# Moving twelve weight subtractions from VectorE to GpSimd in an attention and FFN kernel

## The chip, the cores and the metric

The kernel runs on the 8 cores of one Trainium2 chip. Every core does the same program on its own batch element, and no core waits for another. The metric is the device time of the slowest core in microseconds (us). The profile is of one execution, and its rows are those of that execution's slowest core, core 3. PE is TensorE's matmul and PEld its weight load, DVE is VectorE, ACT is ScalarE, POOL is GpSimd and SP is SyncE, which issues the transfers.

## The reference

```python
x  = L0_attn_x                                   # (8, 512, 512), one batch element per core
xn = layernorm(x)
# attention: 16 heads of 128, T = 512
q, k, v = (xn @ W.T for W in (Wq, Wk, Wv))       # each split into 16 heads
q, k = rope(q), rope(k)
attn = softmax(where(causal, q @ k.T * scale, -inf))
y    = attn @ v
# FFN with ternary weights: 512 -> 1408 -> 512
hdn = silu((xn @ gate_w.T) * gate_s) * ((xn @ up_w.T) * up_s)
out = x + (y / 3) @ Wo.T + (hdn @ down_w.T) * down_s
```

## The kernel before

Every operand of a matmul is kept as two fp32r parts: a high part (the value as ScalarE's copy rounds it to fp32r) and a low part (what is left of it). A product is the sum of three matmuls: low times high, high times low, high times high. So each weight goes through three steps. SyncE loads a tile of 128x512 (a *unit*) into one of five staging buffers (`w_stage`, L415). ScalarE copies it into the high half of its place in a ring of 18 (`w_ring`, L767). Then GpSimd (L922) or VectorE (L979) subtracts the high part from the staged weight and writes the low half. This last step is called a *split* below. Only after a unit's split does its staging buffer take the unit five places later, and TensorE waits for a unit's split before its first product with that unit.

The 97 units have a fixed order: query and key weights of each head (`q`, `k`), value weights of each group of four heads (`v`, four units), output weights of each group (`o`, four units), and then the FFN's `gate`, `up` and `down`. Each unit has a *point*, a place A, B or C in one of the 16 turns (one turn `s` per head, 0 to 15). A point says where in their programs the engines handle the unit. `lo_engine` says which of the two engines makes its low part.

TensorE's order in turn `s` is: the scores of head `s` (L565, L559), the query and key projections of head `s+1` (L234), the transposes of the probabilities of head `s` (L577), a value projection or a part of the output projection (L234), and the product with the values (L595, `p_y`). In turns 12 to 14 the part between transposes and values is the output projection of group 2, `project_out(2, t)` into `p_o`. It takes the units `o 2 0` to `o 2 3` in that order, three matmuls each, and waits for each one's split at its first matmul.

GpSimd works strictly in this order in every turn:

```python
for s in range(H):
    normalise(s)                       # four row blocks of probabilities, L935
    if s < H - 1:
        times_sin(0, s + 1)            # query of the next head, L940
        times_sin(1, s + 1)            # key of the next head, L940
    for point in (A, B, C):
        for u in lo_units(3 * s + point, "pool"):
            split_w(u)                 # L922
```

`normalise(s)` waits for VectorE's reciprocals of the row sums (L1068), which wait for ScalarE's exponentials (L794). The transposes of turn `s` wait for all four blocks of `normalise(s)`. `times_sin(1, s + 1)` waits for ScalarE's copies of the projected key (L784), so it stands behind the end of the key projection. VectorE makes its units of points A between `times_cos(0, s + 1)` (L1072) and `rope(0, s + 1)` (L1078), and those of point C one turn later, behind the reciprocals. ScalarE copies a turn's units of point C ahead of the next turn's exponentials, and waits for each one's transfer there.

Turn 15, with the first FFN products between its heads' work, and the FFN after it hand out the units in alternation; so does the head of the program.

Of the kernel before, what the change touches and what calls it, by code (L numbers as in the profile page):

```python
# [108 lines left out]
A, B, C = range(3)  # L109
# [62 lines left out]
def units_at(point):  # L172
    return [u for u in range(len(UNITS)) if POINT[u] == point]
# [3 lines left out]
def lo_engine(u):  # L177
    point = POINT[u]
    if u <= SPARE_UNIT:
        return "pool" if u in (0, 1, 3) else "dve"  # L180
    turn = units_at(point).index(u)
    if point < 3 * (H - 1) and point % 3 == C and UNITS[u][0] == "o" and UNITS[u][2] == 0:
        return "dve"
    if point == START or point >= 3 * (H - 1):
        return ("pool", "dve")[turn % 2]
    return "dve" if turn == 0 and point % 3 != B else "pool"


LO_ON = [lo_engine(u) for u in range(len(UNITS))]


# [1105 lines left out]
```

## Time and profile before

| what | value |
|---|---|
| median of 3 runs | 330.21 us (330.0 to 330.78) |
| the profiled execution | 332.32 us |
| its span on core 3, from first to last instruction | 330.6 us |
| spans of the other cores | 327.2 to 328.3 us |
| PE busy | 322.9 us, 98% of the span |
| DVE busy | 222.7 us, 67% |
| ACT busy | 209.8 us, 63% |
| POOL busy | 171.2 us, 52% |
| splits on GpSimd (L922, `w_ring`) | 58, mean 1300 ns |
| splits on VectorE (L979, `w_ring`) | 26, mean 994 ns |

Core 3 is some 3 us longer than the other cores; the rows in the last group below show its head. The profile page cuts the span into 40 slices, and a digit is the busy share of a slice in tenths:

```profile
DVE  5567768569966666759574756688999964661334
POOL 2635674556865353577644545778977541310003
```

GpSimd's work is uneven. It has most of it in turns 3, 4, 7, 8 and 11 to 14, which are the turns with more than two units, and there its digits are mostly 7 to 9.

### The profile page before, as it was taken

How to read it: one execution, taken by the hardware profiler on the slowest of the kernel's cores; microseconds unless marked ns; L12 is line 12 of the kernel's file. 1: busy time of each engine (PE TensorE's matmuls, PEld its weight loads, DVE VectorE, ACT ScalarE, POOL GpSimd, SP SyncE). 2: the span in 40 equal slices, each digit the busy share in tenths (PEclk: the TensorE clock that was granted, in tenths of full speed). 3: DMA queues.
4: the chain of work that ended last, by engine and by line, in shares of the span. 5: the costliest groups of instructions: out<-in, count | busy, mean ns of one | idle time of the engine just before them, and what ended most of it. 6: DMA issues, size and time to landing. Idle time of an engine off the chain costs nothing.

```text
span 330.6 us, 4884 instructions; the slowest of 8 cores (327.2 to 330.6 us)
## 1 busy us (share of the span) xinstructions
PE 322.9 (98%) x1635; PEld 275.4 (83%) x1635; DVE 222.7 (67%) x478; ACT 209.8 (63%) x457; POOL 171.2 (52%) x179
## 2 busy tenths in 40 slices
PE   7899999999999999999999999999999999999994
PEld 6788888888888888888888888888888878878883
DVE  5567768569966666759574756688999964661334
ACT  1467768679857565778474748598888766752220
POOL 2635674556865353577644545778977541310003
PEclk9799999999999999999999999999999999999998
DMA  7922220121641202134402020347446365100003
GB/s 185 258 66 95 97 65 12 54 63 63 161 128 31 66 0 63 34 95 127 129 0 63 4 63 3 114 136 195 130 129 170 98 187 185 32 0 2 0 1 132
DMA packets 15595, 28.41 MB, mean 86 GB/s; under 512 B 1872, under 2 KB 1872, under 8 KB 15568
## 3 DMA queue, kind: packets, MB, share of 16 engines
q1 hardware_dynamic: 15568, 28.07, 29.2%
q8 instruction: 15, 0.25, 0.3%
q14 instruction: 12, 0.10, 0.1%
HBM read 27.01 MB, written 1.05 MB: 85 GB/s over the span
## 4 chain that ended last, share of the span: by engine, by line
PE 83%; issue 11%; DMA 2%; POOL 2%; ACT 1%; POOLq 0%; SPq 0%; DVE 0%; ACTq 0%; DVEq 0%
PE p_v L234 14%; PE p_q L234 14%; PE p_k L234 13%; PE p_o L234 13%; PE p_y L595 9%; PE p_sc L565 8%; PE p_sc L577 5%; DMA w_stage<-in_w 2%; PE p_sc L559 1%; PE p_k L463 1%; PE p_y L234 1%; PE p_q L463 1%; PE p_v L504 1%; PE p_y L504 1%; PE p_sc L234 1%
## 5 line engine op out<-in xcount | busy, mean ns | idle before, releaser
L922 POOL TENSOR_TENSOR w_ring<-w_stage,w_ring 128x512 fp32r<-128x512 f32 x58 | 74.2, 1300 | 54.3 <-ACT w_ring L767 53.6
L940 POOL TENSOR_TENSOR swap<-swap,sin 64x512 f32<-64x512 f32 x32 | 41.2, 1289 | 30.4 <-ACT swap L784 30.3
L767 ACT ACTIVATE w_ring<-w_stage 128x512 fp32r<-128x512 f32 x84 | 48.4, 628 | 9.8 <-DMA w_stage<-in_w 9.5
L935 POOL TENSOR_SCALAR probs<-probs,inv_sum 128x512 f32<-128x512 f32 (+1 forms) x64 | 37.6, 606 | 30.1 <-DVE inv_sum L1068 30.1
L794 ACT ACTIVATE probs<-probs,neg_max 128x512 f32<-128x512 f32 (+1 forms) x64 | 35.2, 553 | 27.0 <-DVE neg_max L1061 27.0
L234 PE MATMUL p_q<-xt,w_ring 128*128 128x512 f32 x204 | 49.6, 391 | 0.0
L234 PE MATMUL p_k<-xt,w_ring 128*128 128x512 f32 x204 | 49.2, 389 | 0.0
L234 PEld LDWEIGHTS p_k<-xt,w_ring 128*128 128x128 f32 x204 | 38.3, 188 | 8.0
L1061 DVE CUSTOM_DVE_ANT_0 probs<-p_sc,mask 128x512 f32<-128x512 f32 (+2 forms) x48 | 24.7, 556 | 28.1 <-PE p_sc L565 28.1
L234 PEld LDWEIGHTS p_q<-xt,w_ring 128*128 128x128 f32 x204 | 37.2, 188 | 7.2
L234 PE MATMUL p_o<-w_ring,y 128*128 128x512 f32 x156 | 38.4, 395 | 0.0
L234 PE MATMUL p_v<-w_ring,xt 128*128 128x512 f32 x144 | 35.9, 398 | 0.0
L595 PEld LDWEIGHTS p_y<-probs_t,v 128*128 128x128 f32 x192 | 31.1, 188 | 3.1
L234 PEld LDWEIGHTS p_o<-w_ring,y 128*128 128x128 f32 x156 | 28.4, 188 | 5.3
L595 PE MATMUL p_y<-probs_t,v 128*128 128x512 f32 (+2 forms) x192 | 32.3, 317 | 0.0
L234 PEld LDWEIGHTS p_v<-w_ring,xt 128*128 128x128 f32 x144 | 26.2, 188 | 5.0
L565 PE MATMUL p_sc<-qk 128*128 128x512 f32 (+2 forms) x144 | 28.2, 340 | 0.0
L565 PEld LDWEIGHTS p_sc<-qk 128*128 128x128 f32 x144 | 24.9, 188 | 2.7
L1082 DVE TENSOR_TENSOR probs_t<-p_sc,probs_t 128x384 fp32r<-128x384 f32 (+1 forms) x48 | 27.0, 589 | 0.0
L979 DVE TENSOR_TENSOR w_ring<-w_stage,w_ring 128x512 fp32r<-128x512 f32 x26 | 25.6, 994 | 0.3 <-ACT w_ring L767 0.3
L802 ACT ACTIVATE probs_t<-p_sc 128x384 fp32r<-128x384 f32 (+1 forms) x48 | 23.5, 535 | 0.6 <-PE p_sc L577 0.2
L1072 DVE TENSOR_TENSOR p_q<-p_q,cos 64x512 f32<-64x512 f32 x16 | 11.0, 690 | 16.3 <-ACT swap L784 16.2
(147 smaller groups left out, 515.2 us busy)
## 6 DMA issues: line engine op xcount, KB each, us to landing
w_stage<-in_w SPq DMA_DIRECT2D x96, 256.0 KB, 2.9
acc<-in_x SPq DMA_DIRECT2D x4, 256.0 KB, 5.1
out<-acc SPq DMA_DIRECT2D x4, 256.0 KB, 2.5
mask<-in_w SPq DMA_DIRECT2D x1, 256.0 KB, 9.1
down_s<-in_down_s SPq DMA_DIRECT2D x1, 256.0 KB, 3.4
cos<-in_const SPq DMA_DIRECT2D x1, 128.0 KB, 7.4
sin<-in_const SPq DMA_DIRECT2D x1, 128.0 KB, 8.9
gu_s<-in_ffns SPq DMA_DIRECT2D x1, 11.0 KB, 3.7
```

The lines of the kernel that those rows point to most:

```text
L234: mm = pe.matmul(out, w(a), x(b), start=start and i == 0, stop=stop and i == len(passes) - 1)
L565: mm = pe.matmul(p_sc[bank][:, at:at + width], qk[:, 0, q_part, i * P:(i + 1) * P], qk[:, 1, k_part, 0:width], start=q_part == LO, stop=k_ ...
L595: mm = pe.matmul(p_y[:, j * P:], v[:, g % 2, v_part, j, h * DH:(h + 1) * DH], probs_t[:, p_part, cols], start=j == first and v_part == LO, ...
L767: nc.scalar.activation(w_part(u, HI), staged(u), ACT.Copy).then_inc(w_hi, 1)
L794: nc.scalar.activation(probs[:, cols], probs[:, cols], ACT.Exp, bias=neg_max[:, r:r + 1], scale=-1.0, accum_out=row_sum[:, r:r + 1]).then_ ...
L802: nc.scalar.activation(probs_t[:, HI, cols], p_sc[bank][:, 0:width], ACT.Copy).then_inc(pt_hi, 1)
L922: nc.gpsimd.tensor_tensor(w_part(u, LO), staged(u), w_part(u, HI).bitcast(F32), ALU.subtract).then_inc(w_lo["pool"], 1)
L935: nc.gpsimd.tensor_scalar(probs[:, cols], probs[:, cols], inv_sum[:, r:r + 1], 1.0, ALU.mult, ALU.mult).then_inc(prob_done, 1)
L940: nc.gpsimd.tensor_tensor(swap[0:2 * ROT, c], swap[0:2 * ROT, c], sin[:], ALU.mult).then_inc(qk_sin[c], 1)
L979: nc.vector.tensor_tensor(w_part(u, LO), staged(u), w_part(u, HI).bitcast(F32), ALU.subtract).then_inc(w_lo["dve"], 1)
L1061: nc.vector.tensor_tensor_reduce(out=probs[:, score_cols(i)], in0=p_sc[bank][:, at:at + width], in1=added, scale=-SCALE, scalar=3.0e38, op ...
L1082: nc.vector.tensor_tensor(to, bank, hi.bitcast(F32), ALU.subtract).then_inc(signal, 1)
```

## The change

`lo_engine` decides by point. Before, between the head and turn 15 the first unit of an A or C point went to VectorE and all others to GpSimd. Now GpSimd makes all of them, but a group's first output unit at point C, which has a line of its own and stays on VectorE.

```diff
     if point == START or point >= 3 * (H - 1):
         return ("pool", "dve")[turn % 2]
-    return "dve" if turn == 0 and point % 3 != B else "pool"
+    return "pool"
```

Twelve units move: `q 5` (turn 3, A), `v 2 3` (3, C), `o 0 1` (4, A), `q 9` (7, A), `v 3 2` (7, C), `o 1 1` (8, A), `o 2 1` (11, C), `o 2 3` (12, A), `o 3 2` (13, A), `gate 1` (13, C), `down 1` (14, A) and `up 3` (14, C). GpSimd's splits per turn go from 4, 4, 4, 4, 4, 5, 5, 5 to 6, 5, 6, 5, 5, 6, 7, 7 in turns 3, 4, 7, 8, 11, 12, 13, 14. The orders of TensorE, ScalarE and SyncE stay as they were, and each wait for a moved unit now counts GpSimd's splits.

GpSimd before, from the multiplications by sine in turn 12 to the splits of turn 13 (`swap` holds the swapped halves of query and key):

```order
95 L940 TENSOR_TENSOR swap<-swap,sin 64x512 x2
96 L922 TENSOR_TENSOR w_ring<-w_stage,w_ring 128x512 x5
97 L935 TENSOR_SCALAR probs<-probs,inv_sum 128x512
98 L935 TENSOR_SCALAR probs<-probs,inv_sum 128x384
99 L935 TENSOR_SCALAR probs<-probs,inv_sum 128x256
100 L935 TENSOR_SCALAR probs<-probs,inv_sum 128x128
101 L940 TENSOR_TENSOR swap<-swap,sin 64x512 x2
102 L922 TENSOR_TENSOR w_ring<-w_stage,w_ring 128x512 x5
```

The same stretch of GpSimd in the changed kernel:

```order
95 L940 TENSOR_TENSOR swap<-swap,sin 64x512 x2
96 L922 TENSOR_TENSOR w_ring<-w_stage,w_ring 128x512 x6
97 L935 TENSOR_SCALAR probs<-probs,inv_sum 128x512
98 L935 TENSOR_SCALAR probs<-probs,inv_sum 128x384
99 L935 TENSOR_SCALAR probs<-probs,inv_sum 128x256
100 L935 TENSOR_SCALAR probs<-probs,inv_sum 128x128
101 L940 TENSOR_TENSOR swap<-swap,sin 64x512 x2
102 L922 TENSOR_TENSOR w_ring<-w_stage,w_ring 128x512 x7
```

In turn 12 `o 2 3` is now the first of the six splits in row 96, behind both multiplications by sine. In turn 13 the seven splits of row 102, with `o 3 2` first and `gate 1` sixth, stand ahead of `normalise(14)`.

VectorE before, around the start of turn 12's second half (the split in row 325 is `o 2 1`, that in row 327 is `o 2 3`):

```order
323 L1068 RECIPROCAL inv_sum<-row_sum 128x2
324 L1106 SCALAR_TENSOR_TENSOR acc<-p_o,acc 128x512
325 L979 TENSOR_TENSOR w_ring<-w_stage,w_ring 128x512
326 L1072 TENSOR_TENSOR p_q<-p_q,cos 64x512
327 L979 TENSOR_TENSOR w_ring<-w_stage,w_ring 128x512
328 L1078 TENSOR_TENSOR p_q<-p_q,swap 64x512
329 L1072 TENSOR_TENSOR p_k<-p_k,cos 64x512
```

The same place on VectorE in the changed kernel:

```order
319 L1068 RECIPROCAL inv_sum<-row_sum 128x2
320 L1106 SCALAR_TENSOR_TENSOR acc<-p_o,acc 128x512
321 L1072 TENSOR_TENSOR p_q<-p_q,cos 64x512
322 L1078 TENSOR_TENSOR p_q<-p_q,swap 64x512
323 L1072 TENSOR_TENSOR p_k<-p_k,cos 64x512
```

Both splits are gone from it, and the rope of the query follows its multiplication by cosine directly.

## Rows read from the trace of the kernel before

**Rows 1.** Busy time by stretch: PE, PEld, DVE, ACT, POOL; clock, DMA share, GB/s.

```profile
24.00:323.00 299.00, 299.00 (x1505) 254.52 (x1505) 206.30 (x445) 199.85 (x440) 157.86 (x160) 1.00 0.27 77
```

**Rows 2.** Timeline of GpSimd, turns 12 and 13: start us, us, what, [idle before].

```profile
216.25 1.29 POOL L940 TENSOR_TENSOR swap<-swap,sin 64x512 f32<-64x512 f32 x1 [1.43 <-ACT swap L784]
217.50 1.29 POOL L922 TENSOR_TENSOR w_ring<-w_stage,w_ring 128x512 fp32r<-128x512 f32 x1
219.56 5.07 POOL L922 TENSOR_TENSOR w_ring<-w_stage,w_ring 128x512 fp32r<-128x512 f32 x4 [0.78 <-ACT w_ring L767]
224.61 2.52 POOL L935 TENSOR_SCALAR probs<-probs,inv_sum 128x512 f32<-128x512 f32 x4
```

**Rows 3.** Timeline of TensorE in turn 12.

```profile
215.79 2.99 PE L234 MATMUL p_o<-w_ring,y 128*128 128x512 f32 x12
218.62 2.02 PE L595 MATMUL p_y<-probs_t,v 128*128 128x512 f32 x12
```

**Rows 4.** Timeline of VectorE, its splits in turns 12 and 13.

```profile
214.14 1.23 DVE L979 TENSOR_TENSOR w_ring<-w_stage,w_ring 128x512 fp32r<-128x512 f32 x1
225.20 0.68 DVE L979 TENSOR_TENSOR w_ring<-w_stage,w_ring 128x512 fp32r<-128x512 f32 x1
```

**Rows 5.** Timeline of GpSimd from turn 13 into turn 14.

```profile
229.29 1.30 POOL L940 TENSOR_TENSOR swap<-swap,sin 64x512 f32<-64x512 f32 x1 [0.90 <-ACT swap L784]
230.54 1.30 POOL L922 TENSOR_TENSOR w_ring<-w_stage,w_ring 128x512 fp32r<-128x512 f32 x1
232.61 5.07 POOL L922 TENSOR_TENSOR w_ring<-w_stage,w_ring 128x512 fp32r<-128x512 f32 x4 [0.77 <-ACT w_ring L767]
237.65 2.54 POOL L935 TENSOR_SCALAR probs<-probs,inv_sum 128x512 f32<-128x512 f32 x4
```

**Rows 6.** Timeline of GpSimd where VectorE runs no split beside it.

```profile
157.02 3.78 POOL L922 TENSOR_TENSOR w_ring<-w_stage,w_ring 128x512 fp32r<-128x512 f32 x3 [1.26 <-ACT w_ring L767]
179.31 2.05 POOL L935 TENSOR_SCALAR probs<-probs,inv_sum 128x512 f32<-128x512 f32 x4 [4.00 <-DVE inv_sum L1068]
```

**Rows 7.** Timeline of the weight loads for turn 14's transposes.

```profile
240.63 1.24 PEld L577 LDWEIGHTS p_sc<-ident,probs 128*128 128x128 f32 x10
```

**Rows 8.** Turns 3 and 4: GpSimd, ScalarE, VectorE, SyncE, weight loads of transposes.

```profile
80.94 3.81 POOL L922 TENSOR_TENSOR w_ring<-w_stage,w_ring 128x512 fp32r<-128x512 f32 x3 [1.26 <-ACT w_ring L767]
85.02 2.99 POOL L935 TENSOR_SCALAR probs<-probs,inv_sum 128x512 f32<-128x512 f32 x4 [0.28 <-DVE inv_sum L1068]
...
82.27 1.16 ACT L767 ACTIVATE w_ring<-w_stage 128x512 fp32r<-128x512 f32 x2
...
85.71 1.61 DVE L979 TENSOR_TENSOR w_ring<-w_stage,w_ring 128x512 fp32r<-128x512 f32 x2
...
79.70 0.33 SPq L415 DMA_DIRECT2D w_stage<-in_w  x1
...
88.47 1.24 PEld L577 LDWEIGHTS p_sc<-ident,probs 128*128 128x128 f32 x10
```

**Rows 9.** From the instructions on the staging buffers: their transfers.

```profile
DMA to landing us min/median/max: 2.4/2.9/9.1
```

**Rows 10.** Turn 15: weight loads of transposes, VectorE, TensorE's value products.

```profile
254.25 1.24 PEld L577 LDWEIGHTS p_sc<-ident,probs 128*128 128x128 f32 x10
...
253.66 1.36 DVE L979 TENSOR_TENSOR w_ring<-w_stage,w_ring 128x512 fp32r<-128x512 f32 x1
...
255.75 1.62 DVE L1082 TENSOR_TENSOR probs_t<-p_sc,probs_t 128x512 fp32r<-128x512 f32 x3
...
256.27 2.03 PE L595 MATMUL p_y<-probs_t,v 128*128 128x512 f32 x12
```

**Rows 11.** TensorE's longest wait, and busy time by stretch around it.

```profile
PE p_y L504 <- ACT w_ring L767: 1.5, 1, 1.5
...
7.50:10.90 3.40, 1.84 (x11) 1.35 (x10) 1.34 (x3) 2.33 (x5) 1.68 (x2) 1.00 1.01 322
10.90:14.30 3.40, 3.40 (x16) 3.21 (x15) 3.26 (x10) 0.63 (x1) 2.22 (x3) 0.50 0.90 249
```

## The prediction

> **What bounds the kernel now.** I read first the table of busy time by stretch: from 24 us to 323 us, in 1505 matmuls, TensorE is busy for all of the 299.00 us, at a granted clock of 1.00 [rows 1]. Its list of waits has nothing in that stretch either; its longest wait of all, 1.5 us, lies in the head [rows 11]. So TensorE sets the time alone, and no other engine's relief can shorten anything after the head. What a change on VectorE or GpSimd can do is make TensorE wait, and what counts is how late each result may be. That is read from the timelines of GpSimd and TensorE side by side, turn by turn, where a split moves.
>
> **The change, part by part.** Twelve splits leave VectorE, which costs and gains nothing directly, since TensorE never waits for VectorE now. GpSimd takes twelve more. Four splits in a row start 219.56 and the next instruction starts 224.61 [rows 2], so one takes 5.05/4 = 1.26 us of GpSimd's time, and a lone one has its result 1.29 us after its start. The same 1.26 us holds where VectorE runs no split beside it: three in 3.78 us [rows 6]. A block of normalisation takes 2.05 us where VectorE runs no split [rows 6] and 2.52 us with one VectorE split inside it [rows 2, 4], so one split of VectorE beside it costs 0.47 us.
>
> The Trainium skill has a rule for this: "SBUF — State Buffer", section "Who interferes with whom", says that a VectorE instruction with two SBUF inputs and a GpSimd one that reads SBUF lock each other out for a whole instruction. The trace agrees in kind, but the price here is 0.47 us for a VectorE split of 0.68 us; by the full lock the block in turn 4 below would end 0.2 us later and the sum would be 2.3 instead of 2.1 us.
>
> *Turn 12, `o 2 3`.* TensorE's output projection starts 215.79, and its twelve matmuls give way to the next product at 218.62 [rows 3], a step of 0.236 us; the fourth unit's first matmul, the tenth, starts at 215.79 + 9 x 0.236 = 217.91. Before, VectorE had this unit ready at 214.14 + 1.23 = 215.37 [rows 4]. Now it is GpSimd's first split behind the second multiplication by sine, which ScalarE's copy of the key releases at 216.25 [rows 2]. It therefore takes the place that the next unit's split has now, 217.50 to 218.79. TensorE's tenth matmul waits from 217.91 to at least 218.79, which is 0.88 us, and some 0.1 us more for the release and the weight load. I take 1.0 us, between 0.85 and 1.15. Behind that wait stand the three last matmuls of this output projection and then everything of TensorE; nothing later on TensorE has slack to give it back.
>
> *Turns 13 and 14, `o 3 2` and `gate 1`.* After the second sine of turn 13 (229.29, again released by the key's copy) GpSimd has one split at 230.54, idles 0.77 us, and runs four from 232.61; the normalisation follows at 237.65 and takes 2.54 us with one VectorE split inside [rows 5]. It ends 240.19, and TensorE begins the transposes with a weight load at 240.63 [rows 7]: 0.44 us to spare. Now seven splits stand there: 230.54 + 7 x 1.26 = 239.36, the idle time being filled. The VectorE split inside the normalisation was `gate 1` and is gone, so it takes 2.05 us and ends 241.41. That is 0.78 us behind the transposes' start. Turn 12's wait shifts both sides alike, since the key's copy moves with TensorE. I take 0.8 us with the release, between 0.6 and 1.1.
>
> *Turn 4, `v 2 3` and `q 5`.* GpSimd idles 1.26 us ahead of the three splits at 80.94 [rows 8], so the added `q 5` fits exactly, and `v 2 3` makes four: 80.94 + 4 x 1.26 = 85.98, against 85.02 before. The reciprocals come later too. The unit `o 0 0` was issued at 79.70, when `k 5` was done; that split is now one later, 80.95. With the median landing of 2.9 us [rows 9] it is there at 83.85, while ScalarE's pair of copies began at 82.27 and ended at 83.43, its second some 0.6 us earlier. The exponentials behind it start about 1.05 us late, and the normalisation at 85.02 + 1.05 = 86.07. With 2.05 us and one VectorE split (`o 0 0`, 0.47 us) it ends 88.59, against the transposes' 88.47 [rows 8]. I take 0.1 us, between 0 and 0.4, as a transfer lands earlier or later.
>
> *Turn 15.* Two of GpSimd's sines, seven splits and the normalisation follow turn 14's normalisation: 241.41 + 9 x 1.26 + 2.05 = 254.80, against transposes at 254.25 + 0.8 [rows 10], in time by 0.25 us. VectorE's split of this turn may run into GpSimd's, as it does now (1.36 us instead of 0.68), half a microsecond later against TensorE, and its subtractions of the probabilities (255.75) are needed at the third product of 256.27 [rows 10], with some 0.2 us to spare. I take 0.2 us, between 0 and 0.6.
>
> *The rest* costs nothing: in turns 4, 7, 8 and 11 the added splits fill idle time. In turn 8, for instance, the split `o 1 1` falls into the 1.26 us of idle time ahead of 157.02 [rows 6]. Transfers whose buffer comes free later have a turn or more to land, except those named; `up 3`, `down 1` and `gate 1` are needed in the FFN.
>
> Sum: 0.1 + 1.0 + 0.8 + 0.2 = 2.1 us. The profiled execution took 332.32 us, of which 330.6 us are the span and 1.7 us lie around it; it would take 334.4 us. It is 2.1 us above the median of the runs, as core 3 was late in its head, and the terms lie behind the head, on every core alike. So they are added to the median: 330.21 + 2.1 = **332.3 us**.
>
> **The rivals.**
>
> *The clock falls in a wait.* After the wait of 1.5 us in the head, the stretch from 10.90 to 14.30 ran at a granted clock of 0.50, the lower level [rows 11]. If one of the new waits is followed by such a stretch on any core, 3.4 us at half rate cost another 1.7 us: 334.0 us. For it: the slowest of eight cores counts, and there are two waits. Against it: 1.0 and 0.8 us are shorter, and stand between stretches of full work.
>
> *Only turn 12 waits.* If the splits of turn 13 run a little denser, or the transposes have more slack than the weight load shows, turns 4, 14 and 15 give nothing: 330.21 + 1.0 = 331.2 us. For it: 0.8 us is the difference of two long sums. Against it: seven splits need 8.8 us whatever happens, and none of them can start before the sine of 229.29.
>
> *The lateness spreads.* If the later transfers land at the slow end and the late exponentials add to GpSimd's lateness, turns 4 and 15 give their upper ends and turn 14 its own: 0.4 + 1.1 + 1.1 + 0.6 = 3.2, 333.4 us. For it: SyncE's issues follow the splits one by one. Against it: in turn 14 GpSimd is later than the reciprocals by over half a microsecond in any case.
>
> *GpSimd runs faster alone: not slower.* If GpSimd's pace of 1.26 us were itself a product of VectorE's splits beside it, sine and split together would have to fit between the key's copy (216.25) and the wait at 217.91 less the release, at most 0.8 us each; then turn 14 would be in time as well, and the time would stay 330.2 us. For it: VectorE does the same split in 0.68 us [rows 4], and the two engines do hinder each other. Against it: three splits take 3.78 us with no VectorE split beside them [rows 6]. That the change wouldn't reach `o 2 3` is excluded by the order shown with it.
>
> **How the numbers follow.** The forecast with its own range of 331.7 to 332.9 us has 0.63; the clock 0.12; only turn 12 0.10; the spread 0.10; not slower 0.05. A range of 331.2 to 334.0 us takes in the two ends on the slow side and leaves out the last case and the outer tails. Of this kernel a measurement tells some 0.2% (0.66 us) from no change. All cases but the last are slower by 1.0 us or more, so slower has 0.93; the last gives same 0.05 and, by scatter alone, faster 0.02.
>
> **What would show it.** In the changed profile TensorE's list of waits should hold GpSimd's `w_ring` split at an output projection near 218 us (about 1.0 us, on `p_o`) and GpSimd's normalisation at the transposes of turn 14 (about 0.8 us, on `p_sc`). GpSimd should run seven splits without a gap ahead of that normalisation, which should then take 2.05 us. Before 85 us and between 90 and 215 us TensorE should still be busy throughout. I am wrong if TensorE has no wait near 218 us, if a stretch behind a wait shows the lower clock, or if TensorE waits in turns 7 to 11.

## The result and the profile after

The changed kernel takes 333.79 us in the median of 9 runs (332.62 to 334.39), the kernel before 330.60 us in 10 runs of the same comparison. The ratio is 1.0091, with a 95% interval from 1.0078 to 1.0104: slower by 3.0 to 3.2 us. Every ratio here leaves out the executions in which cores ran at a lower granted clock and took some 20 us or more longer. The forecast was 332.3 us, in a range of 331.2 to 334.0: the time lies inside the range, beyond the likeliest case's own end of 332.9. By the time itself the rival of the clock (334.0) is the nearest, by the difference from the kernel before the rival that the lateness spreads (3.2 us).

The page of the profile after, of its slowest core, core 5: the span, then the busy times, two of the strips of 40 slices, the strip of TensorE's clock, and the chain that ended last:

```profile
span 332.1 us, 4884 instructions; the slowest of 8 cores (329.1 to 332.1 us)
PE 323.2 (97%) x1635; PEld 275.0 (83%) x1635; DVE 209.8 (63%) x466; ACT 210.7 (63%) x457; POOL 183.5 (55%) x191
DVE  4867757757566565757565655667778974661334
POOL 2547555459765445598554446798998541310003
PEclk9999999999999999999999999999999999999999
PE 71%; issue 12%; POOL 7%; ACT 4%; DMA 3%; DVE 2%; POOLq 0%; ACTq 0%; DVEq 0%
```

VectorE lost 12.9 us of work (222.7 to 209.8) and GpSimd gained 12.3 (171.2 to 183.5). GpSimd's digits from turn 12 to turn 14 (the 27th to 31st slice) went from 7, 8, 9, 7, 7 to 9, 8, 9, 9, 8. TensorE does what it did, in more time. The table of busy time by stretch answers to [rows 1]; columns: stretch, its length, then busy time and instructions of PE, PEld, DVE, ACT and POOL, granted clock, DMA share, GB/s:

```profile
24.00:326.00 302.00, 298.88 (x1500) 253.26 (x1500) 191.93 (x431) 199.17 (x438) 170.88 (x170) 1.00 0.28 77
```

Before, nothing of this stretch was idle. Now 302.00 - 298.88 = 3.12 us are. TensorE's list of waits on core 5 says where (the first is `p_sc` at the transposes; 1.3 us on `y` stand at the program's end, before and after):

```profile
PE p_sc L577 <- POOL probs L935: 2.0, 2, 1.6
PE p_o L450 <- DVE y L1134: 1.3, 1, 1.3
PE p_o L234 <- POOL w_ring L922: 0.7, 1, 0.7
PE p_y L595 <- DVE probs_t L1082: 0.4, 1, 0.4
```

These are four waits: the 2.0 us are two of 1.56 and 0.45. Here they are in the timelines of TensorE and of the engine that it waits for (start us, us, what, [idle before <- releaser]), turns 4, 12, 14 and 15 in this order:

```profile
83.25 2.88 PE L234 MATMUL p_k<-xt,w_ring 128*128 128x512 f32 x12
87.69 1.31 PE L577 MATMUL p_sc<-ident,probs 128*128 128x128 f32 x10 [1.56 <-POOL probs L935]
...
215.31 1.30 POOL L940 TENSOR_TENSOR swap<-swap,sin 64x512 f32<-64x512 f32 x1 [1.43 <-ACT swap L784]
216.57 3.77 POOL L922 TENSOR_TENSOR w_ring<-w_stage,w_ring 128x512 fp32r<-128x512 f32 x3
214.85 2.31 PE L234 MATMUL p_o<-w_ring,y 128*128 128x512 f32 x9
217.89 0.96 PE L234 MATMUL p_o<-w_ring,y 128*128 128x512 f32 x3 [0.72 <-POOL w_ring L922]
...
230.62 8.84 POOL L922 TENSOR_TENSOR w_ring<-w_stage,w_ring 128x512 fp32r<-128x512 f32 x7
239.40 2.09 POOL L935 TENSOR_SCALAR probs<-probs,inv_sum 128x512 f32<-128x512 f32 x4
238.67 2.43 PE L234 MATMUL p_k<-xt,w_ring 128*128 128x512 f32 x10
241.54 1.31 PE L577 MATMUL p_sc<-ident,probs 128*128 128x128 f32 x10 [0.45 <-POOL probs L935]
...
254.90 1.27 POOL L922 TENSOR_TENSOR w_ring<-w_stage,w_ring 128x512 fp32r<-128x512 f32 x1
255.05 1.67 DVE L979 TENSOR_TENSOR w_ring<-w_stage,w_ring 128x512 fp32r<-128x512 f32 x1
257.31 1.60 DVE L1082 TENSOR_TENSOR probs_t<-p_sc,probs_t 128x512 fp32r<-128x512 f32 x3
257.02 0.62 PE L595 MATMUL p_y<-probs_t,v 128*128 128x512 f32 x2
258.03 1.68 PE L595 MATMUL p_y<-probs_t,v 128*128 128x512 f32 x10 [0.39 <-DVE probs_t L1082]
```

A matmul's modelled end reaches into the next one's time, so an idle time understates the wait. The wait is better read from start to start: in turn 12 the ninth matmul has started 0.39 us before its end, 214.85 + 2.31 - 0.39 = 216.77, and the tenth should follow 0.23 us later, at 217.00. It started at 217.89, so the wait is 0.89 us. So read, the four waits on each core of the profiled execution are (us; less than 0.1 stands as 0):

| core | turn 4, transposes | turn 12, `p_o` | turn 14, transposes | turn 15, `p_y` | span |
|---|---|---|---|---|---|
| 0 | 0 | 0.87 | 0.56 | 0.74 | 331.0 |
| 1 | 0 | 0.88 | 0.59 | 0.51 | 330.3 |
| 2 | 0.27 | 0.88 | 0.60 | 0 | 329.7 |
| 3 | 0 | 0.89 | 0.58 | 0 | 329.1 |
| 4 | 0.11 | 0.89 | 0.61 | 0.51 | 330.4 |
| 5 | 1.72 | 0.89 | 0.61 | 0.55 | 332.1 |
| 6 | 0 | 0.88 | 0.61 | 0.54 | 330.3 |
| 7 | 1.14 | 0.88 | 0.57 | 0.53 | 331.6 |

The columns of turns 12 and 14 are even. Those of turns 4 and 15 are not, and the two slowest cores are the two with a long wait in turn 4. Take a row's waits, and 0.1 us that the matmul behind the one of turn 12 starts late, from its span, and 327.5 to 328.7 us are left on every core; before, seven cores took 327.2 to 328.3.

What is late in turn 4 shows on core 5. SyncE issues `o 0 0`, ScalarE waits for it ahead of the exponentials, and the reciprocals and the normalisation follow:

```profile
78.22 0.33 SPq L415 DMA_DIRECT2D w_stage<-in_w  x1
82.84 0.63 ACT L767 ACTIVATE w_ring<-w_stage 128x512 fp32r<-128x512 f32 x1 [2.27 <-DMA w_stage<-in_w]
84.81 0.17 DVE L1068 RECIPROCAL inv_sum<-row_sum 128x2 f32<-128x2 f32 x1 [3.14 <-ACT probs L794]
85.08 2.56 POOL L935 TENSOR_SCALAR probs<-probs,inv_sum 128x512 f32<-128x512 f32 x4 [1.83 <-DVE inv_sum L1068]
```

The transfer took 82.82 - 78.22 = 4.6 us, and GpSimd stood idle for 1.83 us ahead of the normalisation. On core 3, without a wait, the copy came 0.87 us after ScalarE was free and GpSimd's normalisation directly behind its splits:

```profile
80.64 0.64 ACT L767 ACTIVATE w_ring<-w_stage 128x512 fp32r<-128x512 f32 x1 [0.87 <-DMA w_stage<-in_w]
82.88 2.56 POOL L935 TENSOR_SCALAR probs<-probs,inv_sum 128x512 f32<-128x512 f32 x4
85.49 1.07 PEld L577 LDWEIGHTS p_sc<-ident,probs 128*128 128x128 f32 x10 [0.29 <-POOL probs L935]
```

### The profile page after: what moved, and what is told of

Its sections match the earlier page's. It is cut to its first block, busy times and chain, and to the rows that moved or that the text cites. A ratio compares the mean times of both kernels' runs of the same rounds, so it can differ in the third digit from the quotient of the medians.

```text
span 332.1 us, 4884 instructions; the slowest of 8 cores (329.1 to 332.1 us)
## 1 busy us (share of the span) xinstructions
PE 323.2 (97%) x1635; PEld 275.0 (83%) x1635; DVE 209.8 (63%) x466; ACT 210.7 (63%) x457; POOL 183.5 (55%) x191
## 4 chain that ended last, share of the span: by engine, by line
PE 71%; issue 12%; POOL 7%; ACT 4%; DMA 3%; DVE 2%; POOLq 0%; ACTq 0%; DVEq 0%
PE p_v L234 12%; PE p_q L234 11%; PE p_k L234 11%; PE p_o L234 11%; PE p_y L595 7%; PE p_sc L565 6%; PE p_sc L577 4%; DMA w_stage<-in_w 3%; POOL w_ring L922 3%; PE p_o L450 2%; POOL swap L940 2%; ACT probs L794 1%; ACT w_ring L767 1%; PE p_y L234 1%; PE p_y L504 1%
## 5 line engine op out<-in xcount | busy, mean ns | idle before, releaser
L922 POOL TENSOR_TENSOR w_ring<-w_stage,w_ring 128x512 fp32r<-128x512 f32 x70 | 89.2, 1301 | 46.1 <-ACT w_ring L767 45.1
L935 POOL TENSOR_SCALAR probs<-probs,inv_sum 128x512 f32<-128x512 f32 (+1 forms) x64 | 35.4, 573 | 29.3 <-DVE inv_sum L1068 29.3
L577 PEld LDWEIGHTS p_sc<-ident,probs 128*128 128x128 f32 x160 | 18.3, 140 | 4.7 <-POOL probs L935 2.8
L577 PE MATMUL p_sc<-ident,probs 128*128 128x128 f32 x160 | 20.2, 273 | 2.0 <-POOL probs L935 2.0
```

Source lines behind the costliest of these rows:

```text
L577: mm = pe.transpose(p_sc[bank][:, to:to + P], probs[:, block_at:block_at + P], ident[:])
L922: nc.gpsimd.tensor_tensor(w_part(u, LO), staged(u), w_part(u, HI).bitcast(F32), ALU.subtract).then_inc(w_lo["pool"], 1)
L935: nc.gpsimd.tensor_scalar(probs[:, cols], probs[:, cols], inv_sum[:, r:r + 1], 1.0, ALU.mult, ALU.mult).then_inc(prob_done, 1)
```

## The experiments

Every edit is in `lo_engine`, ahead of the line `turn = ...`, so lines of these kernels lie 2 higher (4 where two rules were added). Each kernel was timed in five rounds against the kernel before, on the same chip; as the comparisons ran on several chips, two experiments are compared by their ratios. Waits are read from start to start, as above. The first kernels ask whether each wait belongs to the split that the prediction named for it, and in turn 4 whether it is the transfer of `o 0 0` that is late or GpSimd's longer row.

**One unit of turn 12.** First the changed kernel with `o 2 3` given back to VectorE.

```diff
+    if UNITS[u] in [("o", 2, 3)]:
+        return "dve"
```

> The changed kernel with `o 2 3` alone back on VectorE. Theory: TensorE's wait in turn 12's output projection (0.89 us to the matmul behind it, some 0.1 us more at the next) is that unit's lateness alone. The wait is gone, the waits of turns 4, 14 and 15 stay, and the time is 0.9 to 1.0 us below the changed kernel's, about 332.8 us. Rival: the projection is held by GpSimd's whole turn, so that another unit's wait takes its place; then at least 0.5 us of wait remains in turn 12 and the time moves by less than 0.5 us.

Ratio 1.0046 (1.0028 to 1.0064). The wait of turn 12 is gone on all cores, those of turn 14 (0.57 to 0.61) and 15 (0.50 to 0.76, on 6 cores) stay, and turn 4's is 0.1 to 0.4 us on six. By the ratios the time fell by 1.5 us, where 0.9 to 1.0 was expected; the intervals, some 0.6 us either way, don't tell the two apart.

Then the kernel before with that unit alone moved.

```diff
+    if UNITS[u] in [("o", 2, 3)]:
+        return "pool"
```

> The kernel before with `o 2 3` alone moved to GpSimd. Theory: the terms add up, so this one costs 1.0 us by itself (331.6 us), with one wait of about 0.9 us near 218 us on every core and none elsewhere. In turn 13 GpSimd, one split later, pushes the normalisation by under 0.5 us into slack. Rival: the wait in turn 12 gives GpSimd's later turns time to catch up, or takes it from them; then a second wait shows in turns 13 to 15, or the time moves by less than 0.6 us.

Ratio 1.0034 (1.0021 to 1.0046), or 1.1 us. TensorE waits 0.87 to 0.89 us in turn 12 on all eight cores, and nowhere else behind the head but for 0.46 us on core 0 in turn 14. Core 5's list of waits:

```profile
PE p_o L452 <- DVE y L1136: 1.3, 1, 1.3
PE p_o L236 <- POOL w_ring L924: 0.7, 1, 0.7
```

So the wait of 0.9 us, and 0.1 us behind it, belongs to `o 2 3` by itself, alone and in company.

**Turn 4: a late transfer, or a longer row.** The changed kernel with `q 5` back, and with `v 2 3` back.

```diff
+    if UNITS[u] in [("q", 5, 0)]:
+        return "dve"
```

> The changed kernel with `q 5` alone back on VectorE. Disputed is turn 4's wait, which on the two slowest cores of the changed kernel was 1.7 and 1.1 us, not 0.1. Theory A: it comes from the transfer of `o 0 0`, issued one GpSimd split later and landing late; ScalarE stands at it ahead of the exponentials. With `q 5` on VectorE GpSimd makes `k 5` first, as before, and the transfer goes out some 1.26 us sooner, as before. The wait in turn 4 is at most 0.2 us on every core, and the time falls by 1.0 to 1.5 us. Theory B: it comes from GpSimd's four splits in a row ahead of the normalisation (`v 2 3` is the added one); they are still there, so the wait stays at 0.5 us or more on some core, and the time is within 0.4 us of the changed kernel's.

The wait of turn 4 is gone on every core, and `o 0 0` lands in 2.5 to 2.7 us. But the ratio is 1.0075 (1.0061 to 1.0089): the time fell by 0.5 us only, where 1.0 to 1.5 was expected. The slowest core of the profiled execution was now core 2, with 0.69 us in turn 14 and 0.75 in turn 15. When one core's wait goes, another's takes its place as the longest sum.

```diff
+    if UNITS[u] in [("v", 2, 3)]:
+        return "dve"
```

> The changed kernel with `v 2 3` alone back on VectorE; `q 5` stays on GpSimd. Theory A (late transfer of `o 0 0`): it is issued one split late as in the changed kernel, the exponentials are late, and the normalisation of turn 4 now has two VectorE splits inside it; TensorE still waits in turn 4, 0.5 us or more on the slowest core, and the time is within 0.5 us of the changed kernel's or above it. Theory B (GpSimd's row of splits): the fourth split is gone, GpSimd is as early as before, the wait in turn 4 is gone on all cores and the time falls by 1.0 us or more.

Ratio 1.0102 (1.0084 to 1.0121). Turn 4 waits 0.45 to 1.38 us on every core, `o 0 0` landing in 2.9 to 3.8 us. GpSimd's row of splits is one shorter here, and the wait is longer. On core 2:

```profile
82.07 0.63 ACT L769 ACTIVATE w_ring<-w_stage 128x512 fp32r<-128x512 f32 x1 [1.63 <-DMA w_stage<-in_w]
79.52 2.55 POOL L924 TENSOR_TENSOR w_ring<-w_stage,w_ring 128x512 fp32r<-128x512 f32 x2
84.30 3.00 POOL L937 TENSOR_SCALAR probs<-probs,inv_sum 128x512 f32<-128x512 f32 x4 [2.23 <-DVE inv_sum L1070]
```

GpSimd was done with its splits at 82.07 and idle for 2.23 us: not its row but the transfer was late. And with two splits of VectorE inside, the normalisation takes 3.00 us instead of 2.56.

**The same two units alone.** Kernel before, with both, with the first, with the second moved.

```diff
+    if UNITS[u] in [("q", 5, 0), ("v", 2, 3)]:
+        return "pool"
```

> The kernel before with both moves of turn 3, `q 5` and `v 2 3`, and no other. Theory (late transfer of `o 0 0`): TensorE waits at turn 4's transposes by as much as that transfer lands later than about 2.9 us, so by nothing on some cores and by 0.3 to 1.7 us on the slowest, and nowhere else after the head; the time is 0.3 to 1.5 us above the kernel before. Rival (GpSimd's row of splits): the same wait on every core, whatever the transfer does.

Ratio 1.0018 (1.0000 to 1.0035). In the profiled execution `o 0 0` landed in 2.7 to 3.1 us. Where it took 3.06 and 3.08 us turn 4 waits 0.22 us, at 2.98 us 0.12, and on the other five cores nothing: uneven, as the theory has it, but below its 0.3 to 1.7 us.

```diff
+    if UNITS[u] in [("q", 5, 0)]:
+        return "pool"
```

> The kernel before with `q 5` alone moved. GpSimd's row ahead of turn 4's normalisation is as long as before; only the release of `o 0 0`'s buffer is one split later. Theory: the wait of turn 4 is there on every core, some 0.5 us at a landing of 2.9 to 3.0 us and more by what it lands later, since two VectorE splits (`v 2 3`, `o 0 0`) now stand inside the late normalisation; this smaller move costs more than both moves of turn 3 together. The time is 0.6 to 1.5 us above the kernel before. Rival (GpSimd's row): no wait, and the time of the kernel before within 0.2%.

Ratio 1.0084 (1.0066 to 1.0101), or 2.8 us, where 0.6 to 1.5 was expected: one moved split costs nearly as much as all twelve. Turn 4 waits 0.83 to 2.21 us on every core, and 1.2 to 1.3 us, not 0.5, at a landing of 2.9 to 3.0, as three splits of VectorE and not two stand inside the normalisation. On core 0, where `o 0 0` landed in 3.9 us:

```profile
82.31 0.63 ACT L769 ACTIVATE w_ring<-w_stage 128x512 fp32r<-128x512 f32 x1 [1.87 <-DMA w_stage<-in_w]
84.55 3.74 POOL L937 TENSOR_SCALAR probs<-probs,inv_sum 128x512 f32<-128x512 f32 x4 [2.40 <-DVE inv_sum L1070]
85.25 1.60 DVE L981 TENSOR_TENSOR w_ring<-w_stage,w_ring 128x512 fp32r<-128x512 f32 x2
87.37 0.67 DVE L981 TENSOR_TENSOR w_ring<-w_stage,w_ring 128x512 fp32r<-128x512 f32 x1
```

`q 5`'s later split makes the transfer late, and the late normalisation then falls together with three splits of VectorE. The full change takes two of these three (`v 2 3` and `o 0 1`) off VectorE and so mends most of what `q 5` breaks.

```diff
+    if UNITS[u] in [("v", 2, 3)]:
+        return "pool"
```

> The kernel before with `v 2 3` alone moved: GpSimd has four splits in a row ahead of turn 4's normalisation, and the transfer of `o 0 0` goes out as before. Theory (late transfer): no wait over 0.2 us after the head on any core, and the time of the kernel before within 0.2%. Rival (GpSimd's row): a wait of 0.3 us or more at turn 4's transposes on every core.

Ratio 0.9998 (0.9986 to 1.0010). Turn 4 waits an even 0.34 to 0.36 us on every core, whatever the landing. That is the rival's wait: here GpSimd's row is the later one, and two splits of VectorE stand in the normalisation (core 0):

```profile
77.99 5.07 POOL L924 TENSOR_TENSOR w_ring<-w_stage,w_ring 128x512 fp32r<-128x512 f32 x4 [1.26 <-ACT w_ring L769]
83.02 3.01 POOL L937 TENSOR_SCALAR probs<-probs,inv_sum 128x512 f32<-128x512 f32 x4
86.09 1.07 PEld L579 LDWEIGHTS p_sc<-ident,probs 128*128 128x128 f32 x10 [0.60 <-POOL probs L937]
```

Such 0.35 us do not show in the time of the slowest core; the middle one (the median of the eight spans, averaged over the runs) took 328.4 us, 0.4 more than in the kernel before. In the changed kernel, with `o 0 1` gone from VectorE, the row is in time.

Over the 40 core runs of the changed kernel and of those experiments that have one VectorE split inside that normalisation, the wait of turn 4 is nothing up to a landing of 2.86 us and above that the landing less 2.86 us (3.08 gives 0.22, 3.64 gives 0.76, 4.61 gives 1.72). With two such splits (`v 2 3` back) it is the landing less 2.4, with three (`q 5` alone moved) the landing less 1.7. So both causes act, and the transfer sets the uneven part.

**Turns 14 and 15.** The changed kernel with `o 3 2` back, the kernel before with turn 13's two units alone moved, and the changed kernel with turn 15's VectorE split on GpSimd too.

```diff
+    if UNITS[u] in [("o", 3, 2)]:
+        return "dve"
```

> The changed kernel with `o 3 2` alone back on VectorE. Theory: turn 14's wait (0.6 us) comes from the number of GpSimd's splits ahead of the normalisation; with six instead of seven it ends 1.26 us sooner, and the wait at turn 14's transposes is gone on every core. The waits of turns 12 and 4 stay. Turn 15's wait stays and may grow to 1 us, as TensorE is 0.6 us earlier there while GpSimd's row is as long. The time falls by 0 to 0.6 us. Rival: the normalisation is late for another reason (the exponentials, behind `up 1`'s transfer): then at least 0.3 us of wait stays at turn 14.

Ratio 1.0070 (1.0049 to 1.0092). Turn 14's wait falls to 0.14 to 0.17 us on 6 cores; on the other two `o 3 1` landed in 3.4 and 3.5 us, beside 2.8 to 3.2 elsewhere, and 0.41 and 0.49 us remain. Turn 15's stays on seven (0.50 to 0.61), and turn 4's is 0.28 to 0.45 on four.

```diff
+    if UNITS[u] in [("o", 3, 2), ("gate", 1, 0)]:
+        return "pool"
```

> The kernel before with `o 3 2` and `gate 1` alone moved to GpSimd, so that seven splits stand ahead of turn 14's normalisation. Theory: a wait of 0.6 us at turn 14's transposes on every core, none in turns 4, 12 and 15, and a time 0.6 us above the kernel before (about 331.2 us). Rival: the seven splits are late only behind turn 12's wait; then there is no wait, and the time is that of the kernel before within 0.2 us.

Ratio 1.0029 (1.0010 to 1.0048). Turn 14 waits 1.01 to 1.09 us on every core, not 0.6. The reason stands in core 0's timelines: `down 1`, which this kernel leaves on VectorE, is inside the normalisation, which then takes 2.49 us instead of 2.09.

```profile
227.67 8.80 POOL L924 TENSOR_TENSOR w_ring<-w_stage,w_ring 128x512 fp32r<-128x512 f32 x7
236.46 2.49 POOL L937 TENSOR_SCALAR probs<-probs,inv_sum 128x512 f32<-128x512 f32 x4
237.87 0.84 DVE L981 TENSOR_TENSOR w_ring<-w_stage,w_ring 128x512 fp32r<-128x512 f32 x1
```

```diff
+    if UNITS[u] in [("up", 4, 0)]:
+        return "pool"
```

> The changed kernel with `up 4`, VectorE's only split of turn 15's point A, moved to GpSimd as well. Disputed is the wait of about 0.5 us at turn 15's value products. Theory C: VectorE's split of `up 4` stands behind GpSimd's of `gate 4`, which the change made later, and holds back the low parts of the probabilities behind it. Without it the wait at the value products is gone on every core, the waits of turns 4, 12 and 14 stay, and the time falls by 0.5 us, to about 333.2 us. Theory D: VectorE is late there from the exponentials, because `down 3` lands late; then 0.3 us or more of wait stays on at least two cores and the time falls by less than 0.3 us.

The wait of turn 15 is gone on seven of eight cores (0.35 us stay on core 0, where `down 3` landed in 3.7 us), so `up 4` on VectorE was its cause: on core 5 the subtractions of the probabilities start 255.34, ahead of TensorE's first product at 255.87, where in the changed kernel they start 0.29 us behind it.

```profile
255.34 1.62 DVE L1084 TENSOR_TENSOR probs_t<-p_sc,probs_t 128x512 fp32r<-128x512 f32 x3
255.87 2.02 PE L597 MATMUL p_y<-probs_t,v 128*128 128x512 f32 x12
```

The ratio of 1.0078 (1.0053 to 1.0104) doesn't resolve the expected 0.5 us; two cores had 0.46 and 0.76 us in turn 4 in the profiled execution.

**The sum.** Taking away the two uneven waits together, and all four.

```diff
+    if UNITS[u] in [("q", 5, 0)]:
+        return "dve"
+    if UNITS[u] in [("up", 4, 0)]:
+        return "pool"
```

> The changed kernel with two units given to the other engine: q 5 (turn 3) back on VectorE and up 4 (turn 15) on GpSimd, the two edits that by themselves removed the wait of turn 4 and nearly all of that of turn 15. Both theories expect TensorE to wait in turn 12 (0.87 to 0.9 us) and turn 14 (0.55 to 0.7 us) on every core, not in turn 4, and in turn 15 at most on the one or two cores where down 3 lands after 3.6 us. Theory A (what the changed kernel costs beyond the two even terms is the uneven waits of turns 4 and 15, which the slowest core of eight collects): the time is that of the kernel before plus 1.0 + 0.6 = 1.6 us, so a ratio of 1.005 (1.0035 to 1.006), the span of the middle core rises by 1.5 to 1.8 us, and the slowest core stands no further above the middle one than in the kernel before (0.6 to 1.1 us). Rival B (the excess lies elsewhere, as in transfers that are crowded for the whole program or in the FFN): with the waits of turns 4 and 15 gone the ratio stays at 1.0075 or above, and the spans hold time that none of TensorE's listed waits explains.

Ratio 1.0057 (1.0029 to 1.0084), with waits in turns 12 (0.87 to 0.89) and 14 (0.58 to 0.71) on every core and none in turns 4 and 15. The middle core's span rose by 1.55 us, as theory A had it. Rival B's 1.0075 lies inside the interval, so it falls by the waits and the middle core, which lost no more than the even waits, and not by the time. One number missed: the slowest core stood 1.4 us above the middle one, against 1.1 in this comparison's runs of the kernel before and the 0.6 to 1.1 expected.

```diff
+    if UNITS[u] in [("o", 2, 3), ("q", 5, 0), ("o", 3, 2)]:
+        return "dve"
+    if UNITS[u] in [("up", 4, 0)]:
+        return "pool"
```

> The changed kernel with `o 2 3`, `q 5` and `o 3 2` back on VectorE and `up 4` on GpSimd: nine of the twelve moves stay, and one is added. Theory: the four waits are the whole loss, so TensorE waits at most 0.2 us after the head on every core, and the time is that of the kernel before within 0.2%. Rival: nine more splits on GpSimd cost something that no wait of TensorE shows (transfers, the FFN's start); then the time is 0.5 us or more above the kernel before.

Ratio 1.0017 (1.0001 to 1.0033). Turns 4 and 12 wait nowhere. In turn 14 six splits still leave 0.14 to 0.18 us on every core, and two cores have 0.34 and 0.58 us in turn 15, where `down 3` landed in 3.9 and 4.1 us; so on those two the expected 0.2 us at most did not hold. The time is 0.6 us above the kernel before: within the theory's 0.2%, but as much as the rival asked for, which the time therefore doesn't exclude. Core 5's stretch reads as [rows 1] did, since a wait of 0.15 us hides behind a matmul's modelled end:

```profile
24.00:323.00 299.00, 299.00 (x1504) 254.22 (x1503) 194.96 (x433) 198.36 (x438) 168.52 (x169) 1.00 0.29 78
```

No kernel here beats the one before, whose TensorE has nothing to win back between the head and the 1.3 us at the program's end: read from start to start, no matmul is more than 0.11 us late there on any core.

The ladder, with the span of the middle core (the median of eight, averaged over the timed runs) and its rise over the kernel before in the same comparison. Before, the middle core took 328.0 to 328.5 us in four comparisons, and the slowest stood 0.6 to 1.1 us above it; for the changed kernel the runs before beside `q 5` back are taken:

| kernel | ratio | middle core | its rise | slowest above it |
|---|---|---|---|---|
| changed | 1.0091 | 330.4 | 2.2 | 1.35 |
| turn 4 mended (`q 5` back) | 1.0075 | 330.2 | 2.0 | 1.2 |
| turns 4 and 15 mended | 1.0057 | 329.7 | 1.55 | 1.4 |
| all four mended | 1.0017 | 328.8 | 0.3 | 1.2 |
| before, `o 2 3` alone | 1.0034 | 329.2 | 1.0 | 0.75 |

## Why the prediction was right, and where it was wrong

**The bound.** Read rightly: TensorE alone set the time, 12.9 us less of VectorE's work gained nothing, and the time is what TensorE waits. It waits in turns 4, 12, 14 and 15, as named, and not in turns 7 to 11.

**Turn 12, 1.0 us.** Right in mechanism and size: the split took the place behind the key's sine, and TensorE waited 0.87 to 0.89 us and 0.1 behind it on every core. Moving that unit alone and giving it back show it from both sides.

**Turn 14, 0.8 us.** Right in mechanism (seven splits in 8.84 us without a gap, the normalisation in 2.09), too large by 0.2: it measured 0.56 to 0.61. The step that failed is the start of the transposes, taken from their weight load at 240.63 [rows 7]. TensorE loads weights ahead; the first matmul, in the kernel before's timeline of TensorE, starts 0.23 us later:

```profile
240.86 1.25 PE L577 MATMUL p_sc<-ident,probs 128*128 128x128 f32 x10
```

From 240.86 to the forecast end of the normalisation, 241.41, and its release are 0.6 us.

**Turn 15, 0.2 us.** The mechanism was named, the size missed: 0.51 to 0.74 on six cores. The step "half a microsecond later", from the 1.36 us of [rows 10], was too mild. VectorE's split met GpSimd's (255.05 beside 254.90) and took 1.67 us, and the subtractions came 0.29 us behind the first product, where they had started 0.52 ahead of it: 0.8 us later against TensorE, with 0.2 to 0.3 to spare. On core 2 the two splits missed each other. On core 3 VectorE's started 0.22 us first and took 0.80 us, and GpSimd's took 1.72 us instead of 1.27. Neither core waited.

**Turn 4, 0.1 us, between 0 and 0.4.** The term whose upper end failed: at most 0.11 us on five cores, 0.27, 1.14 and 1.72 us on three. The failing step is "with the median landing of 2.9 us" [rows 9]. That row spans 2.4 to 9.1 us, and eight cores take eight draws from it. Moreover, the prediction moved the issue of `o 0 0` alone. But `v 2 3`'s buffer waits for `q 5`'s split, so on core 1 its issue went from 73.72 to 77.12, 3.4 us later. In the kernel before `o 0 0` went out with no weight transfer of its core under way; now it follows `v 2 3`'s by 1.26 us.

**The sum.** 2.1 us is what the middle core lost (2.2: 1.0 + 0.6 + 0.5), by terms that were partly off against each other. The sentence that failed is that the terms lie "on every core alike", so that they can be added to the median time. Two of the four do not, and the time is that of the slowest core, which stands 1.35 us above the middle one, and 0.6 in the runs before beside it: another 0.7. As that distance was up to 1.1 us in other comparisons of the kernel before, this part is the least certain. By the ratios, mending turn 4 gave back 0.5 us and turn 15 another 0.6, each no larger than the intervals.

**The rivals.** The clock did not fall: core 5 waited 1.56 us in turn 4, longer than the 1.5 us behind which [rows 11] show 0.50, and the stretch behind it (columns as above) is at the upper level:

```profile
87.69:91.10 3.41, 3.41 (x20) 3.03 (x21) 2.12 (x4) 3.35 (x7) 2.95 (x3) 1.00 0.24 73
```

With `q 5` alone moved, core 0 waited 2.0 us there, and the granted clock behind it was 1.00 as well.

GpSimd alone was no faster: seven splits took 1.26 us each. The spread has nearly the right time, but not its make-up: turn 14 gave 0.6 and not its 1.1, turn 4 up to 1.7 and not 0.4.

**The price of a VectorE split beside the normalisation.** 0.47 us was forecast. The runs show 2.05 to 2.09 us without one, 2.49 to 2.59 with one, 3.00 with two, 3.74 with three on the way: 0.4 to 0.55 us each, for a split of 0.68 us alone. On VectorE's side the price was nearly the full one. In turn 15 its split took 1.51 to 2.03 us on the six cores that waited there: 0.68 us and the time for which GpSimd's ran beside it, to within 0.13 us. The Trainium skill's rule of a lock for the whole instruction ("SBUF — State Buffer", "Who interferes with whom") agrees with that. GpSimd's normalisation lost less than the 0.68 us of such a lock, the 0.4 to 0.55 above.

**What stays open.** Why a given core's transfer of `o 0 0` took 4.6 us in this execution wasn't found; runs differ (332.6 to 334.4 us), and so does the core that is slowest. Where turns 4 and 15 are mended, the slowest core of the profiled execution stood 1.25 us above the middle one, and most of that is no wait of TensorE: its last transfer of the output landed 3.55 us after its issue, those of the other cores after 2.1 to 2.6. Where all four are mended the slowest core was again the one with the latest last transfer (3.6 us beside 2.3 to 2.7). Whether the averages of 1.4 and 1.2 us come from this too is not shown, as each kernel has one profile. Of the 0.3 us that the middle core still lost there, turn 14's wait is 0.15.

## What to carry to other kernels

Where one engine never waits, moving work between the others can only cost: go along that engine's program, ask of every operand how late it may be, and measure the slack at the matmul, not at its weight load. A split that moves later also delays the transfer behind its buffer. Take a transfer's landing at the slow end of its spread, not its median, and keep apart the waits that are even on all cores, which add up, and the uneven ones, of which the slowest core's sum counts.

## What the runs showed of the hardware

A weight transfer landed the later, the more of its core's own weight transfers were still under way when it was issued. Tallied from the traces before and after over the units from 12 on and eight cores, the mean was 2.7 us with none, 3.1 with one, 3.5 with two and 4.0 to 4.1 with three; nine in ten stayed below 2.9 us with none and below 3.6 to 3.8 with one, and single ones took 5 us. The Trainium skill ("DMA: Bandwidth & Descriptors", "Latency and other measured facts") says that a DMA's fixed cost falls with a lighter load on the memory. The tally agrees in kind, though it counts one core's transfers and not the memory's load.

A wait of 1.56 us on TensorE in the middle of the program left its clock at the upper level (1.00), as did one of 2.0 us in the kernel before with `q 5` alone moved, where one of 1.5 us in the head [rows 11] was followed by 3.4 us at the lower (0.50). What makes the difference isn't shown: the 3.40 us up to the wait's end held 1.35 us of TensorE's work with `q 5` alone moved (core 0), and 1.52 us in the head (5.80 to 9.20 us).
